# Graph attention and mixture kernel: the graph stage's last elementwise part moved from a loop of its own into the second walk

**Profiler page.** One profiled execution on the slowest core, in us unless ns is written; L12 is line 12 of the kernel. 1 busy time (PEld: TensorE's weight loads), 2 busy tenths in 40 slices (PEclk: granted clock), 3 DMA queues, 4 the chain that ended last, 5 costly groups with the idle time before them and its releaser, 6 DMA issues. The chain is left out here.

```text
span 5013.7 us, 71099 instructions
## 1 busy us (share of the span) xinstructions
PE 2613.9 (52%) x11994; PEld 1967.2 (39%) x11996; DVE 3117.7 (62%) x11046; ACT 800.1 (16%) x2548; POOL 3125.6 (62%) x3214
## 2 busy tenths in 40 slices
PE   5500265666655554555555555001379999999300
PEld 4300144444434343333333333001257777777200
DVE  8899477777776666888888555653533333333354
ACT  2100011111111110000000000000234444444100
POOL 1131677777765776777777777445467777777722
PEclk9755578777777777777877777555579999999655
DMA  3000344344433444444443444212112222222134
GB/s 99 27 3 6 69 103 105 104 104 105 102 84 80 107 106 85 106 106 103 105 101 99 109 109 105 58 56 60 34 31 38 35 37 36 37 35 37 23 113 150
DMA packets 302918, 377.84 MB, mean 75 GB/s; under 512 B 181383, under 2 KB 214024, under 8 KB 302788
## 3 DMA queue, kind: packets, MB, share of 16 engines
q0 software_dynamic: 136432, 298.94, 26.1%
q1 hardware_dynamic: 144752, 44.72, 3.9%
q10 hardware_dynamic: 21604, 32.98, 1.8%
HBM read 318.88 MB, written 57.65 MB: 75 GB/s over the span
## 5 line engine op out<-in xcount | busy, mean ns | idle before, releaser
L558 POOL DMA_INDIRECT ring<-table,idx x2736 | 2639.9, 965 | 943.3 <-issue 813.7
L908 PE MATMUL bank<-prod,ident 128*128 128x260 f32 x3712 | 1320.0, 517 | 1136.7 <-DVE prod L1486 1133.7
L908 PEld LDWEIGHTS bank<-prod,ident 128*128 128x128 f32 x3712 | 906.3, 256 | 1489.0 <-issue 1317.0
L1463 DVE TENSOR_TENSOR zbuf<-ring,er 128x16 f32<-128x16 f32 x684 | 121.2, 177 | 1143.1 <-DMA ring<-table,idx 759.4
L1486 DVE TENSOR_TENSOR prod<-ring,bank 128x1040 f32<-128x1040 f32 x464 | 571.3, 1231 | 2.5 <-issue 0.4
L1037 PE MATMUL bank<-region 128*128 128x256 f32 x1600 | 436.7, 420 | 73.8 <-ACT region L784 73.8
L670 ACT ACTIVATE bank<-escore 128x20 f32<-128x20 f32 x464 | 88.5, 191 | 2020.0 <-DVE escore L1476 2011.8
L1037 PEld LDWEIGHTS bank<-region 128*128 128x128 f32 x1600 | 313.3, 206 | 169.7 <-ACT region L784 91.1
L1028 PE MATMUL bank<-big,region 128*128 (+1 forms) x3200 | 376.5, 279 | 5.0 <-DVE row_f L1629 5.0
L1028 PEld LDWEIGHTS bank<-big,region 128*128 128x128 f32 x3200 | 367.0, 194 | 22.9 <-issue 22.9
L886 PE MATMUL bank<-ident,region 128*50 128x128 f32 x2 | 0.8, 410 | 488.2 <-DVEq L1278 488.2
(11 more groups left out here) (338 smaller groups left out, 3708.6 us busy)
## 6 DMA issues: line engine op xcount, KB each, us to landing
ring<-table,idx POOLq DMA_INDIRECT x2736
expert_outputs<-region ACTq DMA_DIRECT2D x100, 256.0 KB
region<-expert_outputs SPq DMA_DIRECT2D x50, 512.0 KB, 4.2
idx<-gnn_slots SPq DMA_DIRECT2D x472, 2.0 KB
table<-row ACTq DMA_DIRECT2D x50, 132.0 KB
big<-in_x SPq DMA_DIRECT2D x5, 1280.0 KB, 11.4
region<-in_L_ffn_W SPq DMA_DIRECT2D x2, 2048.0 KB, 12.3
place<-gnn_steps SPq DMA_DIRECT2D x240, 0.0 KB
```

The costliest lines, as they stand in the source:

```text
L558: pool.indirect_dma_start(tile, None, tab, bass.IndirectOffsetOnAxis(ap=index.bitcast(U32), axis=0)).then_inc(sem, 16)
L908: m = pe.matmul(bank[s % 2][:, 0:w], ident[:, :], prod[s % 2][:, r, :], start=(r == 0), stop=(r == ROUNDS - 1))
L1463: m = mine.put(V.tensor_tensor(zbuf[:, :, :], rg[s][:, :, w:w + 4], er[:, hc].unsqueeze(1).to_broadcast([P, ROUNDS, HEADS]), ALU.add))
```

**Starting point.**

- time, median of 3: 5021.78 us
- profiled execution: time, span: 5015.53 us, 5013.7 us
- VectorE busy: 3117.7 us (62%)
- GpSimd busy: 3125.6 us (62%)
- TensorE busy: 2613.9 us (52%)
- ScalarE busy: 800.1 us (16%)
- DMA packets: 302918, 377.84 MB

**Reference program.**

```python
x = x + _L0_gnn_ref(_layernorm(x), src, dst, ...)      # x2, the first residual
x = x + _L0_ffn_ref(_layernorm(x)[None], ...)[0]

def _gat_layer(h, W, al, ar, b, src, dst, n_nodes, n_heads, d, residual):
    feat = (h @ W).reshape(n_nodes, n_heads, d)
    e = leaky_relu(el[src] + er[dst], 0.2)
    ex = jnp.exp(e - segment_max(e, dst)[dst])
    denom = segment_sum(ex, dst)
    alpha = ex / jnp.where(denom[dst] > 0, denom[dst], 1.0)
    rst = segment_sum(alpha[:, :, None] * feat[src], dst)
    if residual:
        rst = rst + h.reshape(n_nodes, n_heads, d)     # the second layer only
    return jax.nn.elu(rst + b).reshape(n_nodes, n_heads * d)
```

**Modification.** The loop `fin2` is gone. The gnn2 walk now does its work for each tile when its last step is done, by `last_slot`, spread over the four steps of the next body as `slot` is in the gnn1 walk. There is one call of it in each body, whether a tile was finished in it or not. GpSimd scatters its row tile once per body. The bias is added beforehand, in the gnn1 walk, where a copy becomes an addition. For the rows of x, GpSimd gathers x once in rank order between `ordering("gnn")` and `sources("gnn")` into two buffers of five tiles, ScalarE's queue writes these to `x_ranked` in DRAM, and SyncE loads one tile of it plainly in each body of the gnn2 walk. In the mixing, two pairs of semaphores are merged into one pair.

```diff
+            def ranked_x():
+                for n in range(TILES):
+                    h, j = (n // RANKED_TILES) % 2, n % RANKED_TILES
+                    if n == 0:
+                        pool.wait_ge(S("list_nodes_in"), 16)
+                    if j == 0 and n >= 2 * RANKED_TILES:
+                        pool.wait_ge(S(f"ranked_x_out{h}"), 16 * (n // (2 * RANKED_TILES)))
+                    gather(x_got[h][:, j * DIM:(j + 1) * DIM], t["x"], nodes["gnn"][:, n, 0:1], S(f"ranked_x_in{h}"))
...
             ordering("gnn")
+            ranked_x()
             sources("gnn")
...
             walk("gnn2")
-            tiles_loop("fin2", t["x"], x2_dram, tmp, ahead=1)
             sources("ffn")
...
+                def load_x(k):
+                    hold(sp, S("walk_tid_in0"), (done + k) * 16 + 32)
+                    q = sp.value_load(tid[0][0:1, 2:3], min_val=0, max_val=TILES)
+                    if not isinstance(k, int):
+                        hold(sp, S("slot_x_used"), k)
+                    sp.dma_start(slot_x_got, x_ranked...[bass.ds(q, 1), :, :]...).then_inc(S("slot_x_in"), 16)
...
                     for s in range(STEPS):
                         if s == 1 and written is not None:
-                            slot_write(written + 1)
+                            slot_write(written + 1 if L == "gnn1" else done + written + 2)
...
-                    scatter(table["gnn2"], gi[0][:, :], row[0][:, :], S("slot_out"))
-                if L == "gnn1":
+                    scatter(table["gnn2"], ...) if L == "gnn1" else scatter(x2_dram, gi[0][:, :], row[0][:, 0:DIM], S("slot_out"))
+                if L != "ffn":
...
                     for s in range(STEPS):
                         probabilities(done + k, s)
+                        if s == 1:
+                            slot_exps(done + k + 1)
...
+                def last_slot(k, s, q, mine):
+                    if s == 0:
+                        sv = sums[:, at(w)].rearrange("p (h d) -> p h d", h=HEADS)
+                        mine(V.scalar_tensor_tensor(rstd[0]..., sv[:, :, 64:65], 0.0, sv[:, :, 64:65], ALU.is_le, ALU.add))
+                        mine(V.reciprocal(rstd[0][:, :], rstd[0][:, :]))
+                        mine(V.tensor_tensor(slot_x..., sv[:, :, 0:64], rstd[0]..., ALU.mult))
+                        mine(V.tensor_tensor(slot_x, slot_x, big2[:, at(DIM)], ALU.add))
+                        V.tensor_scalar(slot_neg, slot_x, 0.0, None, ALU.min).then_inc(S("slot_neg"), 1)
+                    if s == 1:
+                        dve.wait_ge(S("slot_exp"), done + k + 2)
+                        mine(V.scalar_tensor_tensor(slot_x, slot_neg, -1.0, slot_x, ALU.add, ALU.max))
+                        hold(dve, S("slot_out"), (done + k) * 16 + 32)
+                        dve.wait_ge(S("slot_x_in"), k * 16 + 16)
+                        V.tensor_tensor(row[0][:, 0:DIM], slot_x, slot_x_got, ALU.add).then_inc(S("slot_x_used"), 1)
+                    if s == 2:
+                        dve.wait_ge(S("slot_x_used"), k + 1)
+                        mine(V.tensor_copy(gi[0][:, :], home[:, at(1)]))
+                        dve.sem_inc(S("slot_index"), 1)
...
-                        mine(V.tensor_copy(big2[:, at(DIM)], slot_x))
+                        mine(V.tensor_tensor(big2[:, at(DIM)], slot_x, vecs[:, 5, :], ALU.add))
...
             walk("gnn2")
-            first_gather("fin2", "gnn")
-            with dve.Fori(0, PAIRS) as k:
-                line.enter(k, 2 * 8)
-                by_turns([aggregate("fin2", k, i, vecs[:, 5, :], True) for i in range(2)])
...
```

More of the change, by code:

```diff
@@ L41 @@
 PLACE_TILES = 5
+RANKED_TILES = 5
 GROUP = CHUNKS * P
@@ L126, in S @@
             return sems[name]
[L130 to L133, removed]
+        tile_uses = {"index": (["projf", "mix"], PAIRS), "x_in": (["projf"], 16 * PAIRS + 16),
+                     "index_in": (["projf"], PAIRS + 1),
+                     "x_free": (["projf"], PAIRS), "out_ready": (["projf", "mix"], PAIRS),
+                     "out": (["projf", "mix"], 16 * PAIRS),
                      "var": (["projf"], PAIRS), "std": (["projf"], PAIRS),
-                     "neg": (["fin2"], PAIRS), "exp": (["fin2"], PAIRS),
                      "xn": (["projf"], PAIRS), "T": (["proj1", "projf"], PAIRS),
@@ L193, in build @@
         y_dram = dram("expert_outputs", [TILES, P, EXPERTS * DIM])
-        x2_dram = dram("x2", [SLOTS, DIM])
+        x2_dram = dram("x2", [SLOTS + 1 + P, DIM])
+        x_ranked = dram("x_ranked", [SLOTS + P, DIM])
         big1 = sb("big1", [P, (TILES + 1) * width(64)])
@@ L257, in build @@
         xt, xn, tmp, tmp2 = ([ring_all[:, (2 * n + i) * DIM:(2 * n + i + 1) * DIM] for i in range(2)] for n in range(4))
+        x_got = [ring_all[:, 0:RANKED_TILES * DIM], prod_all[:, :, :, :].rearrange("p a r w -> p (a r w)")[:, 0:RANKED_TILES * DIM]]
         stats1 = prod_all[:, :, :, :].rearrange("p a r w -> p (a r w)")[:, 0:CHUNK_TILES * 6].rearrange("p (n s) -> p n s", s=6)
@@ L377, in build @@
         slot_x, slot_neg, slot_er = vecs[:, 0, :], vecs[:, 1, :], vecs[:, 4, 0:HEADS]
+        slot_x_got = vecs[:, 4, :]
         slot_xT = vecs[:, 3, :].rearrange("p (k n) -> p k n", k=2)
@@ L478, in load_tiles @@
                     sp.dma_start(tid[h][:, :], pairs[s, :]).then_inc(S(f"walk_tid_in{h}"), 16)
+                def load_x(k):
[3 more added lines that the diff above has]
+                        hold(sp, S("slot_x_used"), k)
+                    sp.dma_start(slot_x_got, x_ranked.rearrange("(n p) w -> n p w", p=P)[bass.ds(q, 1), :, :].rearrange("n p w -> (n p) w")).then_inc(S("slot_x_in"), 16)
                 if L == "gnn2":
@@ L488, in walk @@
                     load_place(h, slice(2 + h, 3 + h))
+                if L == "gnn2":
+                    load_x(0)
                 with sp.Fori(0, n) as k:
@@ L497, in walk @@
                         load_tiles(h, bass.ds(2 * k + (2 + h), 1))
+                    if L == "gnn2":
+                        load_x(k + 1)
                 for h in range(2):
@@ L604, in slot_write @@
                     hold(pool, S("slot_index"), k)
-                    scatter(table["gnn2"], gi[0][:, :], row[0][:, :], S("slot_out"))
-                if L == "gnn1":
+                    scatter(table["gnn2"], gi[0][:, :], row[0][:, :], S("slot_out")) if L == "gnn1" else scatter(x2_dram, gi[0][:, :], row[0][:, 0:DIM], S("slot_out"))
+                if L != "ffn":
                     for k in range(2):
@@ L610, in walk @@
                         gathers(k + 2, k)
[L611 to L614, removed]
+                    if L == "gnn1":
+                        slot_write(pool.value_load(counts["gnn"][0:1, 3:4], min_val=1, max_val=MAX_STEPS // STEPS - 1))
+                        slot_write(n)
+                        slot_write(n + 1)
+                        hold(pool, S("slot_out"), n * 16 + 32)
+                    else:
+                        for j in range(3):
+                            slot_write(done + n + j)
+                        hold(pool, S("slot_out"), (done + n) * 16 + 48)
                 else:
@@ L649, in _ @@
             ordering("gnn")
+            ranked_x()
             sources("gnn")
+            for h in range(2):
+                pool.wait_ge(S(f"ranked_x_out{h}"), 16 * TILES // (2 * RANKED_TILES) + 16 * h)
             for i in range(2):
@@ L656, in _ @@
             walk("gnn2")
-            tiles_loop("fin2", t["x"], x2_dram, tmp, ahead=1)
             sources("ffn")
-            tiles_loop("projf", x2_dram, table["ffn"], row_f)
+            tiles_loop("projf", x2_dram[0:SLOTS, :], table["ffn"], row_f)
             walk("ffn")
@@ L676, in walk @@
                         probabilities(done + k, s)
+                        if s == 1:
+                            slot_exps(done + k + 1)
+                slot_exps(done + n + 1)
             def roots(name, k):
@@ L681, in roots @@
                     act.activation(rstd[i][:, 0:1], mv[i][:, 1:2], ACT.Sqrt, bias=eps_col[:, :]).then_inc(tile_sem("std", i), 1)
[L683 to L686, removed]
             def copies(name, k):
@@ L736, in _ @@
                     roots1(c + 2)
+            for c in range(TILES // RANKED_TILES):
+                h = c % 2
+                act.wait_ge(S(f"ranked_x_in{h}"), 16 * RANKED_TILES * (c // 2 + 1))
+                act.dma_start(x_ranked.rearrange("(n p) w -> p n w", p=P)[:, c * RANKED_TILES:(c + 1) * RANKED_TILES, :],
+                              x_got[h].rearrange("p (n w) -> p n w", w=DIM)).then_inc(S(f"ranked_x_out{h}"), 16)
+            act.dma_start(x_ranked[SLOTS:SLOTS + P, :], x_got[1][:, 0:DIM]).then_inc(S("ranked_x_out1"), 16)
             act.wait_ge(S("list_counts_ready"), list_base("gnn", "counts_ready") + 1)
@@ L771, in _ @@
             walk("gnn2")
-            with act.Fori(0, PAIRS) as k:
-                exponentials("fin2", k)
             projection("projf", roots)
@@ L826, in _ @@
```

(37 more changed lines are left out.)

**Estimate beforehand.** The prediction took GpSimd's indirect DMAs to bound the gnn2 walk, with VectorE binding some bodies beside the sort. Its terms, -226 + 106 + 8 = -112 us, gave 4910 us, between 4875 and 4950.

**After the run.** The edit saved 0.66% of the run time.

The changed kernel takes 4990.28 us (median of 4 runs, 4987.5 to 4994.13) beside 5024.08 us for the kernel before on the same chip: a ratio of 0.9934, interval 0.9917 to 0.9951. It is 34 us faster where 112 us were forecast, and it lies above the range. The two profiled executions differ by less, 5013.7 against 4992.3 us of span; what follows accounts for those 21.4 us.

A forecast was written before the change was run, and what follows sets the result against it.

The forecast's parts named there:

- The removed loop: fin2, after the gnn2 walk: its 25 pairs of tiles take about 226 us, and all of that goes.
- tail: After the gnn2 walk's last step: the last tiles' rows delay the next list's gathers by about 8 us.
- The gathers of x in rank order: Beside VectorE's sort of the graph list: 50 gathers, about 65 us of GpSimd, which is idle there, should be hidden.
- The plain bodies: gnn2 walk bodies without the sort: bound by GpSimd, one scatter more adds about 1.3 us to each.
- The bodies beside the sort: 39 gnn2 walk bodies: some become bound by VectorE; 0.8 us added to each, 31 us, besides the scatter's 1.3 us.
- The way to the other side: gnn2 walk: scatter waits hold up the rings 4.5 us a body; 261 us back, about 5065 us; chance of slower 0.02.

**Why the prediction had the direction right and the size wrong.**

**The main cause.** The change took a loop of its own out (223 us between the walk's last addition and the next list's first gather) and lengthened the second walk by 200 us. Of these, 165 us fell on the first 38 bodies (a body is four steps of the walk), in which VectorE also sorts the third attention's list: 25.5 us each, 21.2 before. Two chains of nearly the same length hold such a body. One is VectorE's own program: the tile's arithmetic alone, put into the kernel before, lengthened a body beside the sort from 21.2 to 24.5 us and the kernel by 130 us. The other is GpSimd's scatter and the round over it: VectorE's multiplication frees a ring, four gathers follow, then the scatter, and VectorE waits for that scatter to land before it writes the next row, ahead of its next multiplication; with the arithmetic left out a body still took 24.2 us. With the arithmetic in place, but without the scatter and its wait, it took 25.2 us. Only with both gone did it fall to 21.6 us and the kernel to 4803.7 us, 180 us below the changed kernel, where each alone gave 45 and 25 us.

**The removed loop: right.** 226 us were read from the loop's start and the length of a pair; 231.6 us lay between the walk and the next list, and 8.5 us of tail remain where 8 were forecast.

**The gathers of x in rank order: right.** The forecast was that these 50 gathers hide behind VectorE's sort of the graph list. They began at 304.7 us and were over before 400 us, VectorE was busy for 48.65 of 50 us as before, and the first walk's first multiplication came at 579.9 us, where it had been 580.2 us.

**The plain bodies: right mechanism, a term missing.** The forecast for the 20 bodies without the sort was 1.3 us each, a scatter's time on GpSimd; measured were about 2.0 us (19.9 to 21.9), 35 us in all against about 26. The scatter's own term was right: GpSimd spends 1.25 us on each indirect DMA, gap included, so 17 of them take 21.2 us, where 16 took 19.9. The rest, 0.8 us a body, is GpSimd waiting for VectorE's multiplications to free a ring: 12.3 us in 320 us, where the kernel before had 0.9 us in 350 us. With the scatter left out a body took 21.2 us and not 20, as these waits rose to 18.4 us in 320 us. What makes VectorE late there stays open in part. It is not the arithmetic alone (20.1 us when it was put into the kernel before), nor the wait for the scatter (21.1 us without either); with arithmetic, scatter and wait all gone it was 20.1 us.

**The bodies beside the sort: the step that failed.** The prediction read VectorE's 40 busy us in 50 as room for most of the 2.5 us of new work in a body, and added 0.8 us to GpSimd's 1.3 for the bodies that would overrun: 2.1 us. It was 4.3 us, so 80 us were forecast on these 38 bodies and 165 came. VectorE was idle for 10 us in 50, but that idle time lay inside its own order of work: loads of tile numbers into registers at the start of a body (1.84 us nearly each time), waits for TensorE's sums. The new work did not fill it and made more of it. Between 2000 and 2700 us the "issue" waits ahead of the scores rose from 65.7 us in 33 bodies to 103.5 us in 28, by 1.7 us a body; with the 2.5 us of the eight operations themselves that makes 4.2 us, near the 4.3 us measured.

**The way to the other side: real, but priced as all or nothing.** The prediction named a round in which VectorE waits for the last scatter before it writes the next row, priced it at 4.5 us in every body, and gave a small chance to a slower kernel. The round is there: with the arithmetic left out, the profile books 48.8 us of waiting for the scatter's landing to VectorE in 320 us of the bodies without the sort. Scatter and round cost 2.6 us beside the sort when VectorE's arithmetic is out of the way (24.2 against 21.6 us). An estimate of the split from the two traces between 2000 and 2700 us: about 1.5 us is the scatter's own time on GpSimd (median 1.2 us and a gap of 0.3), and about 1.1 us is GpSimd waiting longer for a freed ring (52.5 us in 29 bodies against 23.6 us in 32). Beside the arithmetic scatter and round add at most 0.3 us (25.5 against 25.2 us), as both chains run at the same time. The wait list of the changed kernel shows 0.2 us for it in 700 us. A wait of zero isn't a proof of slack: when the tile's part was put ahead of the sort's operations, VectorE's "issue" waits fell by 33 us in these 700 us, 27 us of waiting for the scatter appeared, and a body stayed at 25.5 us.

**What to carry to other kernels.**

Idle time inside an engine's own order (register loads, waits between its own operations) was not room here. Before work is moved beside a busy stage, read what ends the idle time: if it is "issue" or the engine itself, count the new work in full, and its waits too. Where VectorE waited for gathers instead (in the kernel before 58.7 us in 350 us of the bodies without the sort), eight operations like the tile's cost only 0.2 us a body, and 3.3 us beside the sort. And when the new work also hands a buffer to another engine and waits for it in the next round, add up that round, from the freeing of the ring to the landing of the write: where two chains are nearly equally long, taking the work off one of them shows little, and only the run without both tells what the stage could do.

**What the runs showed of the hardware.**

The loads of tile numbers by VectorE's sequencer are read here from the place of the idle time in the program. A body of the changed kernel loads three numbers ahead of its first score, which shows as 2.45 to 2.81 us of idle VectorE, and the kernel before two, with mostly 1.84 us. Two more are loaded ahead of the third step's score. They show as mostly 1.12 to 1.23 us when the tile's part, a chain of awaited operations, stands in front, and nearly vanish when two sort operations that aren't awaited do (0.68 us each, one behind the other):

```profile
2320.90 0.18 DVE L1463 TENSOR_TENSOR zbuf<-ring,er 128x16 f32<-128x16 f32 x1 [0.17 <-issue]
```

is the kernel before, with the sort in front, and

```profile
2324.79 0.17 DVE L1518 TENSOR_TENSOR zbuf<-ring,er 128x16 f32<-128x16 f32 x1 [1.22 <-issue]
```

the same place of the kernel after, with the tile's part between the sort and the loads. The name "issue" can cover a wait for a DMA as well: with the arithmetic left out, VectorE's wait for the scatter was booked as "issue" in a body beside the sort (2.66 us) and as a wait for the DMA at the same place in a body without it (3.17 us).
